# Two heads of attention on two 64-row halves of TensorE, staged SBUF to SBUF, with operations over two PSUM banks

### What is the reference?

```python
# layer 0, H = 128
nx = layer_norm(x) * gamma + beta
weights = softmax((nx @ Wq) @ (ctx @ Wk).T * H ** -0.5)
evidence = weights @ (ctx @ Wv)
combined = concat([nx, evidence, cond])
probs = softmax(combined @ router_W)
h = silu(combined @ e_w1[e])                     # 3 experts, 256 wide
routed = sum_e(probs[e] * (h @ e_w2[e]))
x = x + sigmoid(silu(combined @ gate_w1) @ gate_w2) * (routed @ out_w)
# layer 1, 16 heads of 8
xq, xkv = ada_ln(x, cond), ada_ln(ctx, cond)
q, k, v = xq @ Wq, xkv @ Wk, xkv @ Wv            # into heads
attn = softmax(q @ k.T / sqrt(8))                # per sample and head 256 x 512
out = x + (attn @ v) @ Wp
```

### Which lines change?

Two heads make a pair (their columns brought together by the permuted weights wqp and wkp): one on partitions 0 to 63 of q_st and k_st, one on 64 to 127. Seven of the nine products of parts are kept, with one row in eight for the maxima: 64 rows for a head. A tile is two matmuls into two banks, a unit four; the maximum and the exponential each run once over the two banks. The rows are staged from SBUF to SBUF, 16 partitions a DMA of k_st[n::8]. Maxima are handed on per two pairs of heads, and their splitting, that of the queries, x1b and the small additions go from VectorE to GpSimd; p0n, eoa and qf go from VectorE to ScalarE. probs has three slots instead of two, pv joins two heads on one group of 32 columns, hid, eo, s0 and p0T also span two banks, and all orders are new.

```diff
-KR = NP * NP * DH
+HR = 64
+PRODUCTS = ((0, 0), (0, 1), (0, 2), (1, 0), (1, 1), (2, 0), (1, 2))
+MAXROW = len(PRODUCTS)
+NSLOT = 3
+WIDE = ("s0", "p0T", "hid", "eo", "tile", "unit")
...
-        tile.0.2@3 tile.0.3@0 tile.0.4@2 tile.0.5@4 tile.0.6@6 lgT.2@1 tile.0.7@7 hid.2.2@5 hid.2.3@0 hid.2.0@6
+        hid.1.0@4 xqT.0@0 hid.1.1@2 qproj.0@0 lgT.1@6 p0T.2@4 eo.1@2 qm.3@7 pc.2@6 tile.0.7@0 tile.0.1@4
+        tile.0.3@2 hid.2.1@6 tile.0.0@0 tile.0.2@4 hid.2.0@2 tile.0.6@4 tile.0.5@6 lgT.2@0 xqT.1@1 s0.3@4
...
+                for n in range(len(PRODUCTS)):
+                    if PRODUCTS[n][1] == j:
+                        sp.dma_start(k_st[n::8, b % 2, :, :], kp[:, j, :]).then_inc(s_kst[b], 16)
...
-                mm(o, q_st[0:KR, h, t * P:(t + 1) * P], k_st[0:KR, h, :]).then_inc(s["tile"], 1)
+                for half in range(2):
+                    at = slice(half * HR, (half + 1) * HR)
+                    last = mm(o[:, half, :], q_st[at, b, p, t * P:(t + 1) * P], k_st[at, b % 2, p, :])
+                last.then_inc(s["tile"], 1)
...
-                    last = mm(o[:, j * T:(j + 1) * T], k_st[0:KR + NP, h, c * P:(c + 1) * P], q_st[0:KR + NP, h, :])
+                    for end in range(2):
+                        at = slice(end * HR, (end + 1) * HR)
+                        last = mm(o[:, end, j * T:(j + 1) * T], k_st[at, b % 2, p, c * P:(c + 1) * P], q_st[at, b, p, :])
...
-                V.tensor_reduce(mx[:, b, t, h:h + 1], bank("tile", b, i), AX_X, ALU.max, negate=True)\
+                V.tensor_reduce(mx[:, b, t, p, :], wide("tile", b, i), AX_X, ALU.max, negate=True)\
...
-                A.activation(probs[:, g % 2, j, half * 2 * T:(half + 1) * 2 * T], bank("unit", b, u), ACT.Exp)\
+                A.activation(probs[:, q % NSLOT, k:k + 2, half * 2 * T:(half + 1) * 2 * T], wide("unit", b, u), ACT.Exp)\
...
-                    V.tensor_copy(part, rest).then_inc(s["part"], 1)
+                    G.tensor_copy(part, rest).then_inc(s["part"], 1)
...
-                    mm(oz, bias_rows[:, b * NBZ + z, :], onesb[:], stop=False)
+                    mm(o[:, half, 0:n * T], bias_rows[:, b * BZ + z0 // 2, :], picks[:, 0:n * T], stop=False)
```

More of the change, by code:

```diff
@@ L17 @@
 NH, DH = 16, 8
+NPAIR = NH // 2
 GH = 4
-NG = NH // GH
+NQ = NH // GH
 QT = 32
@@ L40 @@
 NADA = 4
+BZ = NBZ // 2
+NC2 = B * BZ + E + 2
+B_EB, B_GB, B_BO = B * BZ, B * BZ + E, B * BZ + E + 1
 ORDER = {
     "pe": """
[L45 to L48, removed]
@@ new lines @@
+        hkvT.3@1 tile.0.9@2 unit.0.2@4 tile.1.2@6 pc.3@0 tile.0.15@2 unit.0.0@4 unit.0.3@6 kproj.3@1 lgT.3@0
+        unit.0.4@4 unit.0.1@2 tile.0.10@6 hid.3.0@0 tile.0.14@4 tile.0.11@6 hid.3.1@2 tile.0.13@4 xqT.2@0
+        unit.0.5@6 pv.0.0@1 tile.1.8@4 qproj.2@0 rows.0.2@6 tile.1.7@2 pv.0.1 rows.0.3@0 unit.0.7@6 tile.1.9@4
+        unit.0.6@2 vproj.3@0 tile.1.4@6 unit.0.8@4 unit.0.9@2 pv.0.2 unit.0.10@4 tile.1.6@6 pv.0.3 unit.0.12@2
+        tile.1.5@4 unit.0.13@6 pv.0.4@1 tile.1.11@2 unit.0.11@4 unit.0.14@6 tile.1.0@4 unit.0.15@2 pv.0.5
@@ new lines @@
+        tile.1.3@6 tile.1.1@4 eo.3@2 tile.1.10@6 vproj.2@4 rows.1.0@5 pv.0.6 tile.1.15@6 rows.1.1@5 pv.0.7
+        tile.2.3@2 tile.2.7@6 unit.1.1@4 oT.0@1 unit.1.0@2 unit.1.5@4 unit.1.2@6 tile.1.12@2 rows.1.2@1
+        tile.1.14@4 unit.1.4@6 tile.2.1@2 onT.0@1 unit.1.6@4 unit.1.3@6 out.0@1 tile.2.0@2 unit.1.7@4 pv.1.0@1
+        tile.1.13@6 unit.1.11@2 unit.1.10@4 pv.1.1 tile.2.2@2 unit.1.9@6 pv.1.2 tile.2.5@4 tile.2.4@2 xqT.3@6
+        rows.1.3@7 pv.1.3 qproj.3@6 tile.2.10@4 rows.2.0@7 unit.1.8@2 tile.2.8@6 tile.2.6@4 unit.1.12@2 pv.1.4@1
@@ new lines @@
+        unit.1.14@6 tile.2.9@2 pv.1.5 unit.1.15@4 unit.1.13@6 tile.2.11@2 pv.1.6 tile.2.14@4 unit.2.3@2
+        tile.2.15@6 pv.1.7 unit.2.0@4 tile.2.12@2 oT.1@1 unit.2.1@6 rows.2.1@0 tile.2.13@2 unit.2.2@4 rows.2.2@0
+        onT.1@1 tile.3.2@6 out.1@0 tile.3.8@2 unit.2.4@4 unit.2.6@6 pv.2.0@1 rows.2.3@0 unit.2.7@4 tile.3.1@2
+        pv.2.1 tile.3.3@6 unit.2.5@4 tile.3.0@2 pv.2.2 tile.3.7@4 unit.2.8@6 pv.2.3 unit.2.12@2 tile.3.5@6
+        tile.3.10@0 unit.2.13@4 rows.3.0@2 unit.2.9@6 unit.2.10@4 tile.3.9@2 unit.2.15@0 unit.2.11@6 tile.3.11@2
@@ L189, with emptied @@
 BANK, BEFORE = {}, {}
+def emptied(kind, numbers):
+    if kind in ("s0", "eo"):
+        return [(EMPTIED_BY[kind], *numbers, t) for t in range(TC)]
+    if kind == "pv":
+        return [(EMPTIED_BY[kind], numbers[0], numbers[1] // (2 * PV))]
+    return [(EMPTIED_BY[kind], *numbers)]
 def place_banks():
@@ L195, in place_banks @@
         if bank is not None:
+            banks = (bank, bank + 1) if kind in WIDE else (bank,)
             BANK[(kind, *numbers)] = bank
-            BEFORE[(kind, *numbers)] = held.get(bank)
-            if kind == "pv":
-                numbers = (numbers[0], numbers[1] // PV)
-            held[bank] = (EMPTIED_BY[kind], *numbers)
+            BEFORE[(kind, *numbers)] = sorted({token for k in banks for token in held.get(k, ())}, key=str)
+            for k in banks:
+                held[k] = emptied(kind, numbers)
 place_banks()
@@ L328, in build @@
         s_cond, s_wkv, s_wq1, s_gw2 = sem("s_cond"), sem("s_wkv"), sem("s_wq1"), sem("s_gw2")
-        s_ones, s_brows, s_kscr, s_qscr = sem("s_ones"), sem("s_brows"), sem("s_kscr"), sem("s_qscr")
-        s_kst = [sem(f"s_kst{half}") for half in range(2)]
-        s_qst = [sem(f"s_qst{g}") for g in range(NG)]
-        s_mrow = [sem(f"s_mrow{g}") for g in range(NG)]
+        s_ones, s_zrow, s_brows, s_qkb = sem("s_ones"), sem("s_zrow"), sem("s_brows"), sem("s_qkb")
+        s_kst = [sem(f"s_kst{b}") for b in range(B)]
+        s_qst = [sem(f"s_qst{b}") for b in range(B)]
+        s_mrow = [[sem(f"s_mrow{b}_{g}") for g in range(len(GROUPS[b]))] for b in range(B)]
         s_store = [sem("s_store0"), sem("s_store1")]
@@ L349, in bank, with wide, wide_row, part_place @@
             return ps[:, BANK[(kind, *numbers)], :]
+        def wide(kind, *numbers):
+            k = BANK[(kind, *numbers)]
+            return ps[:, k:k + 2, :]
+        def wide_row(kind, *numbers):
+            return wide(kind, *numbers).rearrange("p a n -> p (a n)")
+        def part_place(b, g):
+            n = GROUPS[b][g][1]
+            at = sum(GROUPS[i][k][1] == n for i in range(b + 1) for k in range(len(GROUPS[i])) if (i, k) < (b, g))
+            return at % 2 + (0 if n == 4 else 2)
+        def same_place_before(b, g):
+            had = [(i, k) for i in range(b + 1) for k in range(len(GROUPS[i]))
+                   if (i, k) < (b, g) and part_place(i, k) == part_place(b, g)]
+            return had[-1] if had else None
+        def group_of(b, p):
+            return next(g for g, (p0, n) in enumerate(GROUPS[b]) if p0 <= p < p0 + n)
+        def row_parts(b, g):
+            n = GROUPS[b][g][1]
+            return mparts[:, part_place(b, g), :, 0:16 * n].rearrange("p t (s i k) -> p t s i k", s=2, i=8)
         block = ctx.enter_context(nc.Block())
@@ L363, in load_w1, with k_in @@
                     .then_inc(signal, 16)
-            def k_out(b, j):
-                if b > 0:
-                    for half in range(2):
-                        sp.wait_ge(s_kst[half], 16 * NP * b)
+            def k_in(b, j):
+                if b > 1:
+                    sp.wait_ge(*all_of("unit", b - 2, range(2 * NPAIR)))
                 sp.wait_ge(*of("kp", b, 2 * j))
-                sp.dma_start(k_scr[:, j, :, :].rearrange("d h t -> h d t"), kp[:, j, :]).then_inc(s_kscr, 16)
-            def q_out(b, i):
-                if b > 0:
-                    for g in range(NG):
-                        sp.wait_ge(s_qst[g], 16 * b)
-                sp.wait_ge(*of("qp", b, 2 * i))
-                sp.dma_start(q_scr[i].rearrange("d h t -> h d t"), qp[:, i, :]).then_inc(s_qscr, 16)
@@ L381, in k_in @@
-            def k_in(b, n):
-                half, i = divmod(n, NP)
-                heads = slice(half * NH // 2, (half + 1) * NH // 2)
-                if b > 0 and i == 0:
-                    sp.wait_ge(*of("unit", b - 1, NH * (half + 1) - 1))
-                if n == 0:
-                    sp.wait_ge(s_kscr, 16 * NP * (b + 1))
-                sp.dma_start(k_st[i * DH * NP:(i + 1) * DH * NP, heads, :],
-                             k_scr[:, :, heads, :].rearrange("d j h t -> d j (h t)")).then_inc(s_kst[half], 16)
@@ L401, in mrow, with q_in @@
+            def q_in(b, i):
+                sp.wait_ge(*of("qp", b, 2 * i))
+                for n in range(len(PRODUCTS)):
+                    if PRODUCTS[n][0] == i:
+                        sp.dma_start(q_st[n::8, b, :, :], qp[:, i, :]).then_inc(s_qst[b], 16)
             def mrow(b, g):
-                if b > 0:
-                    sp.wait_ge(*of("unit", b - 1, 2 * GH * (g + 1) - 1))
+                p0, n = GROUPS[b][g]
                 sp.wait_ge(*of("mT", b, g))
-                sp.dma_start(q_st[KR:KR + NP, g * GH:(g + 1) * GH, :], mT[:, g, :]).then_inc(s_mrow[g], 16)
```

(206 more changed lines are left out.)

530 lines of the change are left out of this document (243 added, 287 removed).

### Where does the old version spend its time?

One profiled execution on the slowest core, in us unless ns is written; L12 is line 12 of the kernel. 1 busy time (PEld: TensorE's weight loads), 2 busy tenths in 40 slices (PEclk: granted clock), 3 DMA queues, 4 the chain that ended last, 5 costly groups with the idle time before them and its releaser, 6 DMA issues.

```text
span 215.4 us, 4379 instructions
## 1 busy us (share of the span) xinstructions
PE 202.8 (94%) x1538; PEld 139.2 (65%) x1538; DVE 157.7 (73%) x465; ACT 114.1 (53%) x251; POOL 44.3 (21%) x61
## 2 busy tenths in 40 slices
PE   2999999999999999999999999999999999899963
PEld 1597878887886664665558576686675645455632
DVE  7526797377759999996977989779997599961010
ACT  0401473454343246188887466661694961794930
POOL 8732099849006200001000070000100000000000
PEclk9999999999999999999999999999999999856995
DMA  4990010461230000024015460033115241000000
GB/s 117 332 330 14 0 33 24 107 142 49 56 105 13 2 1 3 13 79 115 27 30 114 110 162 11 29 97 88 54 47 123 92 111 30 1 3 0 29 0 24
DMA packets 12148, 14.63 MB, mean 68 GB/s; under 512 B 1893, under 2 KB 9887, under 8 KB 11551
## 3 DMA queue, kind: packets, MB, share of 16 engines
q1 hardware_dynamic: 12069, 14.34, 24.5%
q10 hardware_dynamic: 58, 0.01, 0.0%
HBM read 11.29 MB, written 2.88 MB: 66 GB/s over the span
## 4 chain that ended last, share of the span: by engine, by line
PE 72%; DVE 12%; ACT 9%; issue 3%; DMA 2%; SPq 1%; ACTq 0%; DVEq 0%
PE ps L665 65%; ACT probs L630 8%; DVE mx L1222 8%; PE ps L668 7%; DMA w<-in_L_xcond_e_w 2%; DVE hT L1145 0%; DVE ve L1188 0%; ACT o_sb L637 0%; DVE yacc L1152 0%; DVE mr L1241 0%; DVE mparts L1239 0%; DVE yacc L1157 0%; DVE on L1254 0%; ACT tg L608 0%; ACT mT L621 0%
## 5 line engine op out<-in xcount | busy, mean ns | idle before, releaser
L1222 DVE TENSOR_REDUCE mx<-ps 128x1 f32<-128x512 f32 x128 | 80.9, 682 | 9.2 <-PE ps L665 9.0
L630 ACT ACTIVATE probs<-ps 128x512 f32<-128x512 f32 x128 | 65.6, 616 | 8.5 <-PE ps L665 8.1
L665 PE MATMUL ps<-q_st,k_st 75*128 75x256 bf16 x256 | 35.8, 284 | 1.2 <-ACT probs L630 0.5
L665 PE MATMUL ps<-k_st,q_st 72*128 72x512 bf16 x128 | 36.0, 389 | 0.4
L665 PE MATMUL ps<-probs,vtile 128*32 128x256 f32 x512 | 32.0, 397 | 0.6 <-ACT probs L630 0.4
L665 PEld LDWEIGHTS ps<-q_st,k_st 75*128 75x128 bf16 x256 | 23.5, 101 | 12.3 <-issue 3.4
L665 PEld LDWEIGHTS ps<-probs,vtile 128*32 128x32 f32 x512 | 16.3, 113 | 14.0 <-issue 2.9
L665 PEld LDWEIGHTS ps<-k_st,q_st 72*128 72x128 bf16 x128 | 11.9, 99 | 13.2 <-ACT probs L630 3.7
L601 ACT ACTIVATE tz<-ps 128x512 f32<-128x512 f32 (+1 forms) x16 | 8.7, 546 | 16.7 <-PE ps L665 16.6
L637 ACT COPY o_sb<-ps 128x256 f32<-128x256 f32 x16 | 6.2, 385 | 21.0 <-PE ps L665 20.9
L665 PE MATMUL ps<-nxT,w 128*128 128x256 f32 x48 | 14.3, 380 | 0.0
(11 more groups left out here) (168 smaller groups left out, 311.5 us busy)
## 6 DMA issues: line engine op xcount, KB each, us to landing
k_st<-k_scr SPq DMA_DIRECT2D x24, 192.0 KB
q_st<-q_scr SPq DMA_DIRECT2D x16, 144.0 KB
k_scr<-kp SPq DMA_DIRECT2D x12, 128.0 KB, 2.3
w<-in_L_xcond_e_w SPq DMA_DIRECT2D x3, 384.0 KB, 4.6
c_sb<-in_ctx SPq DMA_DIRECT2D x4, 256.0 KB, 5.5
q_scr<-qp SPq DMA_DIRECT2D x12, 64.0 KB, 2.0
x_sb<-in_x SPq DMA_DIRECT2D x4, 128.0 KB, 5.3
out<-y_sb SPq DMA_DIRECT2D x4, 128.0 KB, 1.7
```

Source lines behind the costliest of these rows:

```text
L630: A.activation(probs[:, g % 2, j, half * 2 * T:(half + 1) * 2 * T], bank("unit", b, u), ACT.Exp)\
L665: return nc.tensor.matmul(out, lhsT, rhs, start=start, stop=stop)
L1222: V.tensor_reduce(mx[:, b, t, h:h + 1], bank("tile", b, i), AX_X, ALU.max, negate=True)\
```

### How fast was the old version?

| | before |
|---|---|
| time of the profiled execution | 217.16 us |
| its span | 215.4 us |
| PE busy (share, instructions) | 202.8 us (94%, 1538) |
| VectorE busy | 157.7 us (73%, 465) |
| ScalarE busy | 114.1 us (53%, 251) |
| GpSimd busy | 44.3 us (21%, 61) |
| granted TensorE clock, mean | 0.966 |
| chain of waits | PE 72%, VectorE 12%, ScalarE 9%, issue 3%, DMA 2% |

### Faster or slower?

The kernel now needs 8.4% less time.

The changed kernel takes 196.96 us (median of 11 runs, 195.57 to 199.07), the one before 215.43 us beside it: 18.5 us less; the ratio is 0.916, 95% interval 0.912 to 0.921. The forecast was 183.5 us in a range of 174 to 198. The profiled execution took 198.72 us and has two stretches at a lower granted clock, 0.83 between 10 and 30 us and 0.83 between 120 and 140 us.

The account below looks back on a forecast made before the run. TensorE was taken to bound the kernel. From 216.5 us, 39 us off TensorE (score products 71.8 to 36, bias matmuls 3) and 6 us given back made 183.5 us, range 174 to 198.

Parts of the forecast that it names:

- the sum: Whole kernel: 216.5 us, less 39 us off TensorE, plus 6 us given back, makes 183.5 us.
- TensorE bounds the kernel: Whole kernel before the change: chain of waits 72% PE (TensorE), busy 202.8 of 215.4 us; predicted to fall to about 164.
- The score products (tiles and units) fall from 71.8 to 36 us: Layer 1 on TensorE: two heads on rows 0 to 63 and 64 to 127 run at once, about halving 71.8 us.
- 6 us are given back by the balance of engines and banks: Layer 1 and the end: TensorE, VectorE and ScalarE near balance with three pairs of banks; 6 us added back.
- Staging in SBUF shortens a hand-over that is rarely on the chain: Hand-over staged in SBUF: claimed shorter, but rarely on the chain of waits; no size given.
- VectorE about 122, ScalarE about 118 us; maxima 1.15 to 1.25 us: Busy times: VectorE from 157.7 to near 122 us, ScalarE from 114.1 to near 118; 64 maxima over two banks.
- Fewer bias matmuls were to save 3 us: TensorE: a few bias matmuls fewer, an estimated 3 us saved.
- If the halves did not overlap, the time would be near 222 us: Rival, layer 1: TensorE keeps about 200 us, slower hand-over on top, near 222 us; chance of slower 0.06.
- Or a less dense TensorE is granted a clock of 0.73 to 0.84 through all of layer 1: Rival, layer 1: the end's low clock throughout, TensorE keeps about 200 us, time near 222; chance of slower 0.06.

### Why was the prediction right in its mechanism, and 13 us too low?

The main cause of the 18.5 us is the overlap of two heads on the two row halves of TensorE. A pair of heads takes 0.22 us where two took 0.43, and with both heads put on one half, all else left as changed, the kernel took 225.0 us instead of 197.0. An estimated 5 us of these 28 belong to a lower granted clock (mean 0.944 against 0.962); the other 23 are still more than the gain. That the measured time lies within the range of 174 to 198 us, by 1 us, is owed to the width of the range: no term of the sum named what cost the 13 us.

- *TensorE bounds the kernel, before and after.* Right in the main. Before, TensorE was busy 202.8 of 215.4 us. After, with 34 us taken off VectorE (maxima over half the columns) the kernel took 195.9 us, with 25 us taken off ScalarE (half the exponentials) 195.0: neither alone paces it.
- *The score products (tiles and units) fall from 71.8 to 36 us.* This is the step that failed: they measure 48.3. The sum halved a busy time, of which only the streaming part can halve: 128 x 0.213 + 256 x 0.110 = 55 us of the 71.8, read from starts inside runs of equal products. That part did halve, to 128 x 0.22 = 28 us. The other 17 us are ends recorded beyond the start of the next product (about 8 us) and products that took longer, some 4 us of it between 180 and 195 us at a granted clock of 0.73; after the change this rest is 20 us, changes of shape included. So an estimated 27 us of streaming came off, not 36: 9 us of the 13.5 by which the forecast missed. Counted from each start to the next, idle left out, the score products went from 63.9 to 38.8 us, 25 less.
- *No price was put on changing TensorE's shape.* Products of 72 and 75 rows followed full ones at no cost; products of 64 rows do not. The shape changes 125 times instead of 24. With 64 changes added by 32 tiny 64-row matmuls of zeros, the kernel took 202.7 us, with as many in the shape of the products around them, which change no shape, 198.2: 0.07 us of time and 0.12 of TensorE for each. At that rate the 101 new changes cost an estimated 7 us of time and 12 of TensorE; the products with the values, for which the sum had no term, went from 32.0 to 34.4 us. The Trainium skill has the rule: "TensorEngine Tiling (Array Packing)", Key Properties, says that a change of tiling mode, not of tile alone, drains TensorE. The trace agrees, with 0.32 us from start to start before another shape against 0.22 before the same.
- *6 us are given back by the balance of engines and banks.* About right in size: idle TensorE rose from 12.6 to 17.4 us. It is a matter of order, though, more than of any engine's load. With the parts of the products with the values moved together, 28 changes of shape fewer and these products down from 34.4 to 30.7 us, the kernel took 204.7 us, since TensorE then waited 15.4 us instead of 6.1 for banks ahead of score products.
- *Staging in SBUF shortens a hand-over that is rarely on the chain.* The second half was wrong, at little cost; whether the hand-over became shorter is not shown. In the chain of waits SyncE went from 1% to 5% and DMA from 2% to 4%. For the last sample SyncE issues 14 transfers one behind the other, some 0.6 us each, and they stand on that chain:

```profile
143.61 5.00 SPq L392 DMA_DIRECT2D q_st<-qp  x7
148.71 4.43 SPq L386 DMA_DIRECT2D k_st<-kp  x7
```

  TensorE itself waited 0.9 us for it, as other work stood in between.
- *VectorE about 122, ScalarE about 118 us; maxima 1.15 to 1.25 us.* Measured 128.2, 116.4 and 1.22. Fewer bias matmuls were to save 3 us; they went from 13.8 to 12.0.
- *If the halves did not overlap, the time would be near 222 us.* With the overlap taken away it was 225.0, with TensorE busy 207.5 us instead of about 200 and the lower clock named above.
- *Or a less dense TensorE is granted a clock of 0.73 to 0.84 through all of layer 1.* It was not: between 160 and 180 us TensorE was busy 18.05 of 20 us at a granted clock of 1.00.

The streaming that did not come off and the changes of shape make up 9 + 7 = 16 us against 13.5 missed. They overlap in part, since the price of leaving 64 rows is also in the score products' 48.3 us, so the split is an estimate. What an order with few changes of shape and no new waits would give stays open: none was tried.

### What carries over to other kernels?

Read what a packed matmul can save from starts inside a run of equal ones, not from its group's busy time; then count how often the order leaves that shape, and price each exit and entry. Joining equal shapes to save these changes pays only if the products moved were not filling a wait for a bank: moved together here, they took 3.7 us less of TensorE and the kernel 7.8 us more. Taking half the work from one consumer at a time shows quickly whether it alone paces the kernel.

### What was not expected of the hardware?

A change between 64-row, 32-column and full matmuls costs TensorE 0.07 to 0.12 us (0.10 behind a pair of halves, 0.07 ahead of one, 0.12 each for the added ones), where a product of two heads takes 0.22 us; between 72, 75 and 128 rows it costs nothing that the trace shows.

An operation of VectorE with two inputs in SBUF is held while GpSimd runs. One of the four operations `ug<-tg,yacc` of the changed kernel took 1.39 us instead of 0.42, and it stands on the chain of waits. VectorE and GpSimd in order of time:

```profile
123.49 1.15 POOL L516 TENSOR_TENSOR kr<-kr,kp 128x512 f32<-128x512 f32 x1
123.53 1.39 DVE L1284 SCALAR_TENSOR_TENSOR ug<-tg,yacc 128x256 f32<-128x256 f32 x1
```

It ends 0.28 us behind GpSimd's operation. The eight traces, of the two kernels and the six experiments, have 32 such operations. The 25 with no GpSimd operation beside them took 0.41 to 0.43 us; the seven that met one took 0.57 to 1.40 us, and each ended 0.28 us behind GpSimd's. "SBUF — State Buffer" of the Trainium skill, section "Who interferes with whom", says that a VectorE instruction with two SBUF inputs contends with a GpSimd instruction that reads SBUF, and calls the port pair that they share an exclusive lock. The traces agree, with the 0.28 us in all seven. In the kernel before none of the four met one, and in each of the other seven traces one did: moving small work from VectorE to GpSimd (busy 44.3 us before, 76.2 after) came with such meetings.
